# Norm of the kernel's own tokens spread beside the groups of z, loads of the state's rows issued behind a store, and one output sum of the last pass issued earlier

**Profiler page.** One profiled execution on the slowest core, in us unless ns is written; L12 is line 12 of the kernel. 1 busy time (PEld: TensorE's weight loads), 2 busy tenths in 40 slices (PEclk: granted clock), 3 DMA queues, 4 the chain that ended last, 5 costly groups with the idle time before them and its releaser, 6 DMA issues.

```text
span 1490.6 us, 23534 instructions; the slowest of 8 cores (1472.0 to 1490.6 us)
## 1 busy us (share of the span) xinstructions
PE 1270.7 (85%) x8148; PEld 787.4 (53%) x8148; DVE 869.4 (58%) x1402; ACT 830.2 (56%) x1134; POOL 184.7 (12%) x245
## 2 busy tenths in 40 slices
PE   1585889978999899999999986666988998998877
PEld 0273334556544766667667454543754665566433
DVE  0158441434105435565454677988998898889832
ACT  1234544567798235456454358767675775677521
POOL 0000000000001045451110113420000000000000
PEclk9856989979899999999999997879999999999989
DMA  9733658577735656877664744530010101100021
GB/s 273 228 129 99 188 183 273 182 228 245 201 133 150 172 159 208 239 204 226 225 193 148 237 131 116 149 118 1 1 58 29 57 15 58 71 2 29 29 85 57
DMA packets 82457, 205.98 MB, mean 138 GB/s; under 512 B 9343, under 2 KB 43183, under 8 KB 80292
## 3 DMA queue, kind: packets, MB, share of 16 engines
q0 software_dynamic: 28528, 113.78, 25.3%
q1 hardware_dynamic: 53812, 90.69, 19.5%
HBM read 170.66 MB, written 33.79 MB: 137 GB/s over the span
## 4 chain that ended last, share of the span: by engine, by line
PE 56%; DVE 15%; ACT 10%; issue 9%; DMA 5%; SPq 3%; POOL 1%; DVEq 0%; ACTq 0%; POOLq 0%
PE psum L987 12%; PE psum L805 11%; PE psum L754 11%; PE psum L941 9%; PE psum L696 5%; PE psum L868 2%; DMA f_wr<-w_in_t 2%; DVE b_h L1460 2%; PE psum L840 2%; DVE b_hs L1389 2%; DMA f_xr<-x_rev_t 2%; DVE b_ev L1384 2%; DVE f_xt L1318 1%; DVE f_xl L1325 1%; ACT f_q L1556 1%
## 5 line engine op out<-in xcount | busy, mean ns | idle before, releaser
L941 PE MATMUL psum<-b_xq,b_w1q 128*128 128x257 f16 x2048 | 272.2, 290 | 78.4 <-DVE b_ev L1384 66.6
L941 PEld LDWEIGHTS psum<-b_xq,b_w1q 128*128 128x128 fp8e4 x2048 | 207.3, 103 | 151.8 <-issue 103.8
L987 PE MATMUL psum<-b_w2q,b_hq 128*128 128x512 fp8e4 x1024 | 246.2, 391 | 15.0 <-DVE b_x2t L1496 10.9
L987 PEld LDWEIGHTS psum<-b_w2q,b_hq 128*128 128x128 f16 x1024 | 102.6, 101 | 125.0 <-issue 28.6
L1389 DVE SCALAR_TENSOR_TENSOR b_hs<-b_ev,c_cw,b_hs 128x512 f32<-128x512 f32 x128 | 112.4, 878 | 20.4 <-ACT b_hs L1726 20.4
L1730 ACT ACTIVATE b_hs<-b_hs,c_cw 128x512 f32<-128x512 f32 x128 | 91.5, 717 | 52.1 <-DVE b_hs L1392 52.0
L1392 DVE SCALAR_TENSOR_TENSOR b_hs<-b_ev,c_cw,b_hs 128x512 f32<-128x512 f32 x128 | 97.0, 758 | 13.7 <-DVE b_hs L1389 0.5
L1726 ACT ACTIVATE b_hs<-b_ev,c_cw 128x512 f32<-128x512 f32 x128 | 90.2, 707 | 3.0 <-DVE b_h L1460 2.5
L1663 ACT ACTIVATE f_sq<-f_xr 128x2048 f32<-128x2048 f32 (+2 forms) x34 | 60.5, 1826 | 43.3 <-DMA f_xr<-x_rev_t 38.5
L696 PE MATMUL psum<-f_xh,f_wh 128*128 128x410 bf16 x320 | 69.7, 365 | 12.9 <-ACT f_o L1528 12.9
L1460 DVE TENSOR_TENSOR b_h<-b_hs,b_kbc 128x2048 int8<-128x2048 f32 x32 | 70.8, 2284 | 8.3 <-ACT b_kbc L1776 8.3
(11 more groups left out here) (232 smaller groups left out, 2072.4 us busy)
## 6 DMA issues: line engine op xcount, KB each, us to landing
f_xr<-x_rev_t POOLq DMA_DIRECT2D x15, 2048.0 KB, 12.4
b_wca<-w_t POOLq DMA_DIRECT2D x33, 512.0 KB, 4.6
f_pk<-w_t POOLq DMA_DIRECT2D x16, 1024.0 KB, 8.1
b_wcb<-w_t POOLq DMA_DIRECT2D x32, 512.0 KB, 4.8
b_wcx<-w_t POOLq DMA_DIRECT2D x21, 512.0 KB, 5.1
f_xt<-xo_t SPq DMA_DIRECT2D x5, 1640.0 KB, 10.1
s_sz<-f_o SPq DMA_DIRECT2D x40, 205.0 KB, 5.9
f_lab<-s_logat SPq DMA_DIRECT2D x16, 512.0 KB, 6.8
```

Source lines behind the costliest of these rows:

```text
L941: e.matmul(psum[:, o:o + 257], sb_w1q.ap()[:, wo:wo + 128], x[:, c:c + 257], start=k == 0, stop=k == KD - 1).then_inc(*F_T.up("mm", w, mh))
L987: e.matmul(ps[4 + (t % 2) * 2 + half], sb_hq[i].ap()[:, kh * 128:kh * 128 + 128], sb_w2q.ap()[:, kh * D + half * 512:kh * D + half * 512 + ...
```

**Starting point.**

| what | value |
|---|---|
| median of 3 runs | 1491.1 us |
| the profiled execution's own time / its span | 1492.19 / 1490.6 us |
| spans of the cores | 1472.0 to 1490.6 us |
| mean granted TensorE clock of the cores | 0.924 to 0.938 |
| busy: PE / DVE / ACT / POOL | 1270.7 / 869.4 / 830.2 / 184.7 us |
| share of the chain that ended last: PE / DVE / ACT / DMA | 56 / 15 / 10 / 5% |
| costliest rows of PE: FFN's first product L941, its second L987 | 272.2 and 246.2 us |

**Task.**

```
# x: (2, 8192, 1024)
def layer(x):
    x = x + layernorm(ssm(layernorm(x)))
    return x + layernorm(ffn(layernorm(x)))

def ssm(x):
    residual = x
    xn = (x - mean) / sqrt(var + 1e-5) * ln_g + ln_b
    x_proj, z = split(xn @ W_in.T + b_in)            # z: half of the 2048 columns
    z = silu(z)
    B_proj = x_proj @ W_B.T * dt.mean()              # 16 states
    x_mean = causal_conv(B_proj, mean_d exp(t * log_A))   # over the whole sequence
    y = (x_mean @ W_C.T + D_skip * x_proj) * z
    return y @ W_out.T + b_out + residual

def ffn(x):                                          # quantized activations and weights
    h = silu(depthwise_conv1d(bit_linear(x, w1), conv_w, conv_b))   # 4096 wide
    return bit_linear(h, w2)
```

**Change tried.** Early part: the own statistics are computed in two pieces, columns 47 to 54 after runs 0 and 1 ("own0") and columns 55 to 64 after run 4 ("own1"). Runs 2 to 4 come between thirds of the norm of tiles 0 and 1. Tiles 2 to 4 are normalized in thirds behind groups 2 to 10; the small products for them stand behind groups 1, 4 and 7. The 28 shift and constant products (L672 to L681) move from ahead of group 0 to behind group 11.

State: SyncE's wait for the state's rows in HBM, and the five loads of them, move from behind group 35's store to behind group 36's.

Last pass: the statistics and the output sum of tile 10 move between the quantizations of the hidden tiles 0, 1 and 2. Tile 15's last eviction and store are split into two halves.

```diff
+OWN1 = 55
+AT_AB = {1: 2, 4: 3, 7: 4}
+AT_SH = 11
+AT_NORM = {2 + 3 * p + j: (2 + p, 3 * j, 3 * j + 3) for p in range(3) for j in range(3)}
@@ sync
-        for n in range(2, NTC):
-            s_xt(e, n)
+        s_xt(e, 2)
...
+            if i in (1, 4):
+                s_xt(e, 3 if i == 1 else 4)
...
+            if i == AT_GZ:
                 e.wait_ge(*XMST.end())
                 for g in range(5):
                     e.dma_start(out=sb_xms.ap()[16 * g:16 * g + 16, :], in_=s_xm[...]).then_inc(*XMLD.dma())
-            if i == AT_GZ:
...
+        for half in range(2):
+            e.wait_ge(*H_V.at("out", 15, half))
+            e.dma_start(out=capd(d_out, 15 * 128 * D + half * 512, [[D, 128], [1, 512]]), ...)
@@ tensor
-        for v in range(NOWN):
+        for v in range(2):
             t_run(e, v)
-            if v:
-                t_chunks(e, v - 1)
-        t_chunks(e, NOWN - 1)
-        e.wait_ge(*CO_V.at("own"))
-        for n in range(2):
-            t_ab(e, n)
-        ... (shift and constant products)
+        for v in range(2):
+            t_chunks(e, v)
+        e.wait_ge(*CO_V.at("own0"))
+        t_ab(e, 0)
+        t_run(e, 2)
+        t_ab(e, 1)
+        t_chunks(e, 2)
+        t_run(e, 3)
+        t_chunks(e, 3)
+        t_run(e, 4)
         for i, (mi, n) in enumerate(GROUPS):
-            if mi == 0 and n + 2 < NTC:
-                t_ab(e, n + 2)
...
+            if i == 0:
+                t_chunks(e, 4)
+            if i in AT_AB:
+                e.wait_ge(*CO_V.at("own1"))
+                t_ab(e, AT_AB[i])
+            if i == AT_SH:
+                t_shift(e)
@@ vector
-        v_cols(e, 47, NC, "own")
+        v_cols(e, 47, OWN1, "own0")
         for mi in range(2):
             v_wlo(e, mi)
-        for n in range(2):
-            v_norm(e, n)
-            ...
+        v_norm(e, 0, 0, 3)
+        v_rawt(e, 2)
+        v_norm(e, 0, 3, 5)
+        v_chunks(e, 2)
+        v_norm(e, 0, 5, 7)
+        v_rawt(e, 3)
+        v_norm(e, 0, 7, KD + 1)
+        v_chunks(e, 3)
+        v_rawt(e, 4)
+        v_norm(e, 1, 0, 2)
+        v_wlo(e, 2)
+        v_norm(e, 1, 2, 4)
+        v_chunks(e, 4)
+        v_norm(e, 1, 4, 5)
+        v_cols(e, OWN1, NC, "own1")
+        v_norm(e, 1, 5, KD + 1)
         for i, (mi, n) in enumerate(GROUPS):
-            if mi == 0 and n + 2 < NTC:
-                v_norm(e, n + 2)
...
+            if i in AT_NORM:
+                v_norm(e, *AT_NORM[i])
@@ v_hquant
                 e.tensor_tensor(h8_of(i, half), hs_slice(i, half), ...)
+            if w == 3 and i == 0:
+                v_ffn2_stats(e, 10)
+            if w == 3 and i == 1:
+                v_ffn2_out(e, 10)
-        if w:
+        if 0 < w < 3:
             v_ffn2_stats(e, 4 * (w - 1) + 2)
@@ scalar
+        a_sq(e, 1)
         for mi in range(2):
             a_whi(e, mi)
-        for v in range(1, NOWN):
-            a_sq(e, v)
-        a_cols(e, 47, NC, "own")
-        for n in range(2):
-            a_ab(e, n)
-        a_xhi(e, 0)
-        a_whi(e, 2)
-        a_xhi(e, 1)
+        a_cols(e, 47, OWN1, "own0")
+        a_sq(e, 2)
+        a_ab(e, 0)
+        a_xhi(e, 0, 0, 3)
+        a_ab(e, 1)
+        a_xhi(e, 0, 3, 5)
+        a_sq(e, 3)
+        a_xhi(e, 0, 5, KD)
+        a_whi(e, 2)
+        a_sq(e, 4)
+        a_xhi(e, 1, 0, 5)
+        a_cols(e, OWN1, NC, "own1")
+        a_xhi(e, 1, 5, KD)
         for i, (mi, n) in enumerate(GROUPS):
-            if mi == 0 and n + 2 < NTC:
-                a_ab(e, n + 2)
-                a_xhi(e, n + 2)
+            if i - 1 in AT_AB:
+                a_ab(e, AT_AB[i - 1])
...
+            if i in AT_NORM:
+                a_xhi(e, *AT_NORM[i][0:2], min(AT_NORM[i][2], KD))
@@ a_hquant
+            if w == 3 and i == 0:
+                a_ffn2(e, 10)
```

More of the change, by code:

```diff
@@ L582, in sync @@
                 s_xqld(e, w + 1)
[L583 to L586, removed]
+        e.wait_ge(*H_V.at("out", 14))
+        e.dma_start(out=capd(d_out, 14 * 128 * D, [[D, 128], [1, D]]), in_=sb_x2t.ap()[:, 0:D]).then_inc(*OUT[0].dma(14))
+        for half in range(2):
+            e.wait_ge(*H_V.at("out", 15, half))
+            e.dma_start(out=capd(d_out, 15 * 128 * D + half * 512, [[D, 128], [1, 512]]),
+                        in_=sb_x2t.ap()[:, D + half * 512:D + half * 512 + 512]).then_inc(*OUT[1].dma(15, half))
         e.wait_ge(*OUT[0].end())
@@ L813, in t_item_state, with t_shift @@
                  ).then_inc(*GT_T.up("item", q))
+    def t_shift(e):
+        e.wait_ge(*AB_A.end())
+        for f in range(2):
+            for j, (mat, c0) in enumerate(((sb_sh1.ap(), CPAST), (col_first(), CPAST - 1))):
+                e.matmul(ps[6][:, 300 + f * NT:300 + (f + 1) * NT], mat, cc((R1, TM)[f], c0, c0 + NT),
+                         start=j == 0, stop=j == 1).then_inc(*SH_T.up())
+        for jc in range(KD):
+            e.matmul(ps[6][:, 400:416], ones_bc, mg[:, jc * 32:jc * 32 + 16], start=jc == 0, stop=jc == KD - 1
+                     ).then_inc(*SH_T.up())
+        for jc in range(KD):
+            e.matmul(ps[6][:, 416:432], col_bc(vc("bc", jc)), sb_m.ap()[:, jc * 16:jc * 16 + 16], start=jc == 0,
+                     stop=False).then_inc(*SH_T.up())
+        for ic in range(KD):
+            e.matmul(ps[6][:, 416:432], col_bc(vc("binx", ic)), sb_wbt.ap()[:, ic * 32:ic * 32 + 16], start=False,
+                     stop=ic == KD - 1).then_inc(*SH_T.up())
     def t_wsum(e, wi):
@@ L1028, in vector @@
                       bass.AP(psum.tensor, 5 * 512, [[4096, 128], [RV, KD], [1, 16]])).then_inc(*SU_V.up("m"))
-        for v in range(NOWN):
+        for v in range(2):
             v_rawt(e, v)
-            if v:
-                v_chunks(e, v - 1)
-        v_chunks(e, NOWN - 1)
-        v_cols(e, 47, NC, "own")
+        for v in range(2):
+            v_chunks(e, v)
+        v_cols(e, 47, OWN1, "own0")
         for mi in range(2):
             v_wlo(e, mi)
-        for n in range(2):
-            v_norm(e, n)
-            if n == 0:
-                v_wlo(e, 2)
-                e.wait_ge(*SH_T.end())
[L1042 to L1045, removed]
-            if mi == 0 and n + 2 < NTC:
-                v_norm(e, n + 2)
+        v_norm(e, 0, 0, 3)
[14 more added lines that the diff above has]
+        v_norm(e, 1, 5, KD + 1)
+        for i, (mi, n) in enumerate(GROUPS):
+            if i - 1 == AT_SH:
+                e.wait_ge(*SH_T.end())
+                e.tensor_copy(sb_xc.ap(), ps[6][:, 300:300 + 2 * NT]).then_inc(*SH_V.up())
+                e.tensor_copy(c12[:, 0:16], ps[6][:, 400:416]).then_inc(*SH_V.up())
+                e.tensor_scalar(c12[:, 16:32], ps[6][:, 416:432], dt[:, 16:17], None, op0=ALU.mult).then_inc(*SH_V.up())
             for j in range(3, NZ):
@@ L1142, in vector @@
             v_hquant(e, w)
-        v_ffn2_out(e, 10)
         for t in range(11, 16):
@@ L1310, in ab_of, with v_norm @@
         return sb_ab.ap()[:, (n % 2) * 2 * TC + f * TC:(n % 2) * 2 * TC + f * TC + TC]
-    def v_norm(e, n):
+    def v_norm(e, n, k0, k1):
         e.wait_ge(*XTLD[n % 2].at(n))
         e.wait_ge(*AB_A.at(n))
-        for k in range(KD + 1):
+        for k in range(k0, k1):
             if k < KD:
@@ L1494, in v_ffn2_out @@
         x = sb_x2t.ap()[:, (t % 2) * D:(t % 2) * D + D]
-        e.wait_ge(*H_A.at("x", t))
-        e.scalar_tensor_tensor(x, pair(b), rs, x, op0=ALU.mult, op1=ALU.add).then_inc(*H_V.up("stt", t))
-        H_V.found[("out", t)] = H_V.n
+        if t < 15:
+            e.wait_ge(*H_A.at("x", t))
+            e.scalar_tensor_tensor(x, pair(b), rs, x, op0=ALU.mult, op1=ALU.add).then_inc(*H_V.up("stt", t))
+            H_V.found[("out", t)] = H_V.n
+            return
+        for half in range(2):
+            xh_ = x[:, half * 512:half * 512 + 512]
+            e.wait_ge(*H_A.at("x", t, half))
+            e.scalar_tensor_tensor(xh_, ps[b + half], rs, xh_, op0=ALU.mult, op1=ALU.add
+                                   ).then_inc(*H_V.up("out", t, half))
     def scalar(e):
@@ L1690, in a_ab, with a_xhi @@
             e.activation(ab_of(n, f), ps[6 + f][:, 0:TC], AF.Copy).then_inc(*AB_A.up(n))
-    def a_xhi(e, n):
-        for k in range(KD):
+    def a_xhi(e, n, k0, k1):
+        for k in range(k0, k1):
             e.wait_ge(*XN_V.at("x", n, k))
@@ L1807, in a_ffn2 @@
         e.wait_ge(*X2LD[t % 2].at(t))
-        e.activation(x, x, AF.Identity, bias=hcolumn(t, 1)).then_inc(*H_A.up("x", t))
+        if t < 15:
+            e.activation(x, x, AF.Identity, bias=hcolumn(t, 1)).then_inc(*H_A.up("x", t))
+            return
+        for half in range(2):
+            xh_ = x[:, half * 512:half * 512 + 512]
+            e.activation(xh_, xh_, AF.Identity, bias=hcolumn(t, 1)).then_inc(*H_A.up("x", t, half))
     def gpsimd(e):
```

**Outcome.** New time over old: 0.9672, so faster.

The kernel with the change takes 1443.05 us (median of 4 runs, 1439.81 to 1458.76), the kernel before 1491.06 us; the ratio is 0.9672, 95% interval 0.965 to 0.9693. The highest of the four is an execution in which the cores of one die ran at a lower clock; all ratios leave such executions out, and the times given further on are the means of the others. Measured once more in a later round, on chip 10 (which chip the first measurement used is not on record), the same kernel took 1456.3 us beside 1496.3 us for the kernel before, ratio 0.9733 (0.9683 to 0.9783). The gain is 48 us in the first measurement, 40 us in the second.

The account below looks back on a forecast made before the run. The prediction took three TensorE waits on the path to the end as the bound, with groups and runs setting the pace after the early one; 27 + 4 + 12.3 = 43 us gained gave 1448 us, range 1434 to 1464.

Parts of the forecast that it names:

- The last pass: TensorE idles or nearly so for 12.6 us behind tile 10's sum; moving the sum up was to give 11.5 us.
- the state's loads behind the store: Group 36's store, holding the last eviction, can start some 7 us earlier; loads of the state's rows then limit, so 4 us.
- Group 3: Early part: with statistics after run 1, group 3 starts near 123 us in place of 146.25, 23 us earlier.
- the spread of statistics: Early part, on TensorE: begins near 70 us in place of 88.73, with statistics computed after run 1.
- From group 3 to the last run of the past: Remaining norm waits vanish, but moved shift products (about 6 us) and waits for runs' loads take most: 4 us more.
- the split tail: End of the last pass: splitting the tail was to give 0.8 us.
- The way to a slower time: Runs' loads return the early gain, shift products cost 6 us, clock falls 1% later (14 us): about 1496 us; slower: 0.03.
- all three places: TensorE's waits in the early part, state and last pass, all on the path to the end: 27, 4 and 12.3 us.

Follow-up runs that it names:

- run 4: Not a follow-up: a numbered run inside the kernel, ahead of group 0; forecast through near 97 us, it was through at 89 us after the change.
- run 1: Not a follow-up: a numbered run inside the kernel, after which own statistics begin; its products ended at 53 us after the change, 60 before.

**Why the prediction was right, and where its terms were off.**

The forecast was 1448 us, the measured time is 1443 us. The main cause of the 48 us gained is the placing of the norms of tiles 2 to 4. Before, ScalarE's eviction of group 0 and its squares for later runs stood behind a whole norm of 17 us. With these norms in thirds behind the groups and nothing else changed, the last run of the past ended 25.8 us earlier (244.3 for 270.1 us, mean of the cores), and the kernel took 1467.5 us (mean of two executions) beside 1496.3. With all the early changes the last run ended 32.8 us earlier, so the earlier statistics, with the moved shift products, add 7 us to the thirds. The last pass adds 12 us (12.0 measured alone), the state's loads behind the store 4 us (4.4 in the trace of that change alone, 36.3 for 40.7 us).

Point by point, as forecast and as measured (means of the cores, but for the times of the slowest core where that is said):

- Group 3 was forecast 23 us earlier; it came 32.4 us earlier. This is the term that was sized wrong, and its error is in the start: the spread of statistics was put near 70 us and group 0 near 97, and on the slowest core they came at 60 and 89. ScalarE's squares of run 1 moved ahead of the two weight splits, which the forecast doesn't mention; the products of run 1 ended at 53 us for 60, and the columns and their spread hang on them. Run 4, ahead of group 0, was through at 89 us and not at 97.
- From group 3 to the last run of the past 4 us more were forecast; nothing came (126.9 us before, 126.5 after). The reasons were named, but weigh more than was allowed for. The shift products took 8.0 us on the slowest core for the 6 assumed, since the clock fell among them; loads of runs stopped TensorE for 3.4 to 10.9 us a core, 6.5 on the mean. With the thirds alone, shift products where they had been, the same stretch took 116.6 us. So the 16.9 us by which the other early changes bring group 3 forward (127.7 to 110.8) shrink to 7.0 by the last run. Of the 9.9 us lost 8.0 are the shift products and 1.5 longer waits on loads (6.5 for 5.0 us); this is a sum over two traces, and no run moves the shift products alone.
- The forecast weighed start and thirds together and didn't ask which of them carries the gain. With the earlier start kept and the norms whole behind groups 2, 5 and 8, the kernel took 1488.2 us, ratio 0.9984. There two cores ran at a granted clock of 0.81 and set the time; on the six others the last run of the past ended at 257.9 us, 9 to 12 us earlier than in three traces with the early part unchanged (266.7 to 270.1). So the start wins about 10 us by itself and 7 us on top of the thirds, which win 25.8 by themselves.
- The loads of the state's rows behind the store of group 36 were forecast to give 4 us; in the whole change the stretch from the last group to the first output product is 4.2 us shorter.
- The last pass was forecast to give 11.5 us and the split tail 0.8; they gave 12.5 and 0.5. TensorE idled for that one sum and for nothing behind it: 325 products now run without a gap.
- The way to a slower time was loads that give back the early gain, and a lower clock from denser work. The mean granted clock of the cores rose instead, from 0.924 to 0.938 up to 0.943 to 0.953: with fewer waits a core fell to the lower level 21 to 26 times in place of 23 to 30, and spent 137 to 167 us there in place of 187 to 227. Yet the direction was not empty: in the dense stretch from 115 to 275 us some cores are granted 0.81. With only the early part of the change six of eight cores had it in the traced execution; they ended the last group of z 20 us later than the two others, and the gain was 17 us, where the marks of the whole change give 32 us by that point. The forecast spread such a loss over all later stages at 1%; what was seen lies in one stage, on some cores, at 20 us.

So the mechanism was right in all three places, and that the sum of 43 us came near 48 is in part luck: 9 us too little before group 3 stand against 4 us too much behind it and 2 us lost in stretches that the forecast left out.

What stays open is what brings the 0.81 level to one core and not to another, and how much of it is the chip and how much the kernel.

**What to carry to other kernels.**

Here a short eviction stood in ScalarE's program behind a helper pass of 17 us, and TensorE waited 12.92 us for it, though ScalarE was busy for only 56% of the span. Look for such evictions first, and cut the long pass into pieces that fit beside one group. An earlier start is worth only what the next limit leaves: here 16.9 us of start became 7.0 us, because moved products and loads stood behind it. The parts timed alone (early part 0.9883, last pass 0.9941, state's loads 0.9977) make 0.980 together, and the whole is 0.967 to 0.973; its second time is from another chip than the parts', and of the first the chip is not on record. In such a case compare the granted clock core by core before looking for an interaction in the code.

**What the runs showed of the hardware.**

The granted clock has a third value beside the two levels of 1.2 and 2.4 GHz. With only the early part of the change, six cores held 0.81 from about 115 to 275 us, but for some 10 us at the lower level; from 120 to 195 us TensorE was busy for 72.8 to 75.0 of 75 us on them, and eight products of a group took 1.84 us where they take 1.55 at 1.00. The cores 6 and 7 beside them went between 1.00 and the lower level and never had it. With the norms whole it was cores 4 and 5, and with the whole change on chip 10 cores 6 and 7. With the thirds alone on that same chip, and with the whole change in the first measurement, no core had it in that stretch; the kernel before had all cores at 1.00 from 230 to 270 us, once its waits were over. Each is one execution. Elsewhere the level is short: in the kernel before the cores 4 to 7 had it together, for 4.7 to 4.9 us from about 474 us on.
